# The expert sweep of the second layer partly in a register loop, and longer TensorE warm-up in a two-layer vision tower

## What was changed

`sweep` now puts tiles 8 to 17 of layer 1 into a register loop of 5 rounds with two tiles (6 chunks) each, on TensorE, ScalarE and VectorE; tiles 0 to 7 and 18 to 20 and all of layer 0 stay unrolled. Inside the loop every semaphore value that depends on the tile is computed in registers. For TensorE, VectorE also packs four consecutive expert numbers into one word (base 9); the loop reads one word a round and takes the numbers apart by modulo and division. The unrolled tiles read their expert numbers when they start, no longer two tiles ahead. Packing adds two small VectorE instructions for each layer. The warm-up before the attention goes from 8 to 16 matmuls.

```diff
--- before.py
+++ after.py
@@ -70,6 +70,9 @@
         self.routed = (top * T + E * (SLOTS - 1)) // SLOTS
         self.tiles = self.first + self.routed
         self.experts = E + shared
+        self.start = self.first + (3 if shared else 4)
+
+
         self.a, self.b, self.d = 2 * hid, hid, hid // P * D
         self.cols = self.a + self.b + self.d
 
@@ -253,11 +256,12 @@
         tag_w = sb("tag_w", [P, 2])
         rs = sb("rs", [TP, 4, NT])
         slotf = sb("slotf", [TP, NT])
+        te_pairs = sb("te_pairs", [TP, 24])
         slot = sb("slot", [TP, 2, 2, NT], mybir.dt.uint32)
         chosen = sb("chosen", [TP, NT, E], BF16)
         te = sb("te", [TP, E, 24])
         tef = sb("tef", [TP, 24])
-        tei = sb("tei", [TP, 2, 24], mybir.dt.int32)
+        tei = sb("tei", [TP, 2, 2, 24], mybir.dt.int32)
         rounded = tl[0].up.bitcast(BF16)[:, :, 0:D]
 
         block = ctx.enter_context(nc.Block())
@@ -297,10 +301,22 @@
             if not isinstance(value, int) or value > 0:
                 eng.wait_ge(s, value)
 
-        def sweep(L, step):
-
-
-            for n in range(LAYERS[L].tiles):
+        def sweep(eng, L, step):
+
+
+            lay = LAYERS[L]
+            if L == 0:
+                for n in range(lay.tiles):
+                    step(n, n % 2)
+                return
+            start = lay.start
+            for n in range(start):
+                step(n, n % 2)
+            rounds = (lay.tiles - start - 3) // 2
+            with eng.Fori(0, rounds) as i:
+                for t in range(2):
+                    step(2 * i + (start + t), (start + t) % 2)
+            for n in range(start + 2 * rounds, lay.tiles):
                 step(n, n % 2)
 
 
@@ -643,9 +659,19 @@
                     if isinstance(n, int):
                         if n not in known:
                             known[n] = 0 if n < lay.first else pe.value_load(
-                                tei[0:1, L, n:n + 1], min_val=0, max_val=lay.experts - 1)
+                                tei[0:1, L, 0, n:n + 1], min_val=0, max_val=lay.experts - 1)
                         return known[n]
                     return None
+
+                def four(n):
+                    word = pe.value_load(tei[0:1, L, 1, ds(n - 2, 1)], min_val=0, max_val=lay.experts ** 4 - 1)
+                    digits = []
+                    for _ in range(3):
+                        digits.append(pe.snap(word % lay.experts))
+                        word = pe.snap(word // lay.experts)
+                    return digits + [word]
+
+                in_loop = []
 
                 if L == 0:
                     pe.wait_ge(sem("te_ready0"), 1)
@@ -658,16 +684,20 @@
                 turn_x(0, 0)
 
                 def step(n, par):
-                    recent = [expert(n - b) if n >= b else 0 for b in range(3)]
+                    if isinstance(n, int) and n == lay.first and L == 1:
+                        pe.wait_ge(sem(f"te_ready{L}"), 1)
+                    if isinstance(n, int):
+                        recent = [expert(n - b) if n >= b else 0 for b in range(3)]
+                    else:
+                        if par == lay.start % 2:
+                            in_loop[:] = four(n)
+                        at = 2 + (par - lay.start) % 2
+                        recent = [in_loop[at], in_loop[at - 1], in_loop[at - 2]]
                     e = recent[0]
                     pe.wait_ge(sem("land_used"), 2 * e + 2 * (1 + L * E))
                     for c in range(CH):
                         q = CH * n + c
                         gate_up(n, par, c, e)
-                        if L == 1 and c == 1 and lay.first <= n + 2 < lay.tiles:
-                            if n + 2 == lay.first:
-                                pe.wait_ge(sem("te_ready1"), 1)
-                            expert(n + 2)
                         if c == 0 and not (isinstance(n, int) and n == lay.tiles - 1):
                             turn_x(n + 1, 1 - par)
                         if not isinstance(n, int) or q >= 2:
@@ -676,7 +706,7 @@
                             back = -((c - 3) // CH)
                             down(q - 3, (CH * par + c + 1) % 2, n - back, (par + back) % 2, (c - 3) % CH, recent[back])
 
-                sweep(L, step)
+                sweep(pe, L, step)
                 Q = CH * lay.tiles
                 for q in range(Q - 3, Q):
                     if q >= Q - 2:
@@ -691,7 +721,7 @@
 
 
             pe.wait_ge(sem("h_new"), 2 * NT + 1)
-            warm(7, 8)
+            warm(7, 16)
             transposes(xn, 2)
             pe.wait_ge(sem("ld_attn"), 112)
             for n in range(4 * HA):
@@ -948,7 +978,7 @@
                         if c == CH - 1 and isinstance(n, int) and 2 <= n < lay.first + 2 and lay.first:
                             store(n - 2, par)
 
-                sweep(L, step)
+                sweep(act, L, step)
                 for q in range(CH * lay.tiles - 2, CH * lay.tiles):
                     turned_h(q, q % 2)
                 if L == 0:
@@ -1373,7 +1403,7 @@
 
                 if lay.first == 0:
                     read_tags(0, 0)
-                sweep(L, step)
+                sweep(dve, L, step)
                 use_tags(lay.tiles - 1, (lay.tiles - 1) % 2)
                 for n in range((CH * lay.tiles - 3) // CH, lay.tiles):
                     made(n, n % 2)
@@ -1427,7 +1457,11 @@
                                      start.unsqueeze(2).to_broadcast([TP, E, J]), ALU.is_ge))
                 link(V.tensor_reduce(tef[:, 0:J], tj.rearrange("p e j -> p j e"), AX_X, ALU.add))
                 link(V.tensor_scalar(tef[:, 0:J], tef[:, 0:J], float(lay.experts - E - 1), None, ALU.add))
-                V.tensor_copy(tei[:, L, lay.first:lay.tiles], tef[:, 0:J]).then_inc(sem(f"te_ready{L}"), 1)
+                link(V.tensor_copy(tei[:, L, 0, lay.first:lay.tiles], tef[:, 0:J]))
+
+                link(V.scalar_tensor_tensor(te_pairs[:, 0:J - 1], tef[:, 1:J], float(lay.experts), tef[:, 0:J - 1], ALU.mult, ALU.add))
+                V.scalar_tensor_tensor(tei[:, L, 1, lay.first:lay.tiles - 3], te_pairs[:, 2:J - 1], float(lay.experts ** 2),
+                                       te_pairs[:, 0:J - 3], ALU.mult, ALU.add).then_inc(sem(f"te_ready{L}"), 1)
 
             logits = ps[0:TP, 7, 0:NT * E].rearrange("p (n e) -> p n e", n=NT)
             norm(1, add_state_space)
```

## The program it belongs to

```python
scores = jnp.sqrt(jax.nn.softplus(flat @ gate_w))
_, indices = jax.lax.top_k(scores + gate_bias, 2)
weights = jnp.take_along_axis(scores, indices, axis=1)      # then normalised
y = _expert(flat, w1s, w2s, w3s)                            # shared expert
gate_h = jnp.minimum(jnp.einsum('td,edi->eti', flat, w1), 10.0)
up_h = jnp.clip(jnp.einsum('td,edi->eti', flat, w3), -10.0, 10.0)
out_e = jnp.einsum('eti,eid->etd', jax.nn.silu(gate_h) * up_h, w2)
routed = jnp.einsum('etd,te->td', out_e, combine)
return (y + routed).reshape(B, T, D)
```

## Where the time went without the edit

| | |
|---|---|
| time, median of 3 (lowest to highest) | 515.16 us (512.07 to 518.78) |
| the profiled execution: its time, its span | 518.78 us, 517.0 us |
| PE / PEld / DVE / ACT / POOL busy | 398.3 / 270.4 / 352.6 / 232.6 / 250.9 us |
| instructions in the profile | 8066 |
| instruction queues (q8, q14) | 39 packets, 0.51 MB |
| mixture of layer 1 on TensorE | about 387 to 501 us of the span |

### One profiled run, no edit

One profiled execution on the slowest core, in us unless ns is written; L12 is line 12 of the kernel. 1 busy time (PEld: TensorE's weight loads), 2 busy tenths in 40 slices (PEclk: granted clock), 3 DMA queues, 4 the chain that ended last, 5 costly groups with the idle time before them and its releaser, 6 DMA issues. The chain is left out here.

```text
span 517.0 us, 8066 instructions
## 1 busy us (share of the span) xinstructions
PE 398.3 (77%) x2522; PEld 270.4 (52%) x2549; DVE 352.6 (68%) x772; ACT 232.6 (45%) x546; POOL 250.9 (49%) x183
## 2 busy tenths in 40 slices
PE   3877866767777772499964989697989999999970
PEld 2755523544456551156644743346846666666640
DVE  3567688999998973155654457779676777777752
ACT  3343466424743011166742612131357767676640
POOL 0050057999998913602235999955067911121210
PEclk9968966888989995599996899889699999999985
DMA  8922000230531043341106456480483321111004
GB/s 261 331 82 91 1 1 20 91 112 22 214 113 41 1 148 129 99 162 55 55 32 173 168 174 206 168 294 1 123 307 119 98 80 40 45 38 45 27 16 110
DMA packets 26839, 55.50 MB, mean 107 GB/s; under 512 B 4576, under 2 KB 15872, under 8 KB 26624
## 3 DMA queue, kind: packets, MB, share of 16 engines
q1 hardware_dynamic: 16208, 42.07, 24.5%
q10 hardware_dynamic: 8288, 8.12, 5.8%
q0 software_dynamic: 2304, 4.80, 2.8%
HBM read 48.33 MB, written 10.42 MB: 114 GB/s over the span
## 5 line engine op out<-in xcount | busy, mean ns | idle before, releaser
L397 PE MATMUL ps<-big 128*128 (+8 forms) x1382 | 261.1, 328 | 63.2 <-DVE big L1249 29.7
L397 PEld LDWEIGHTS ps<-big 128*128 128x128 bf16 (+4 forms) x1409 | 144.6, 114 | 136.8 <-issue 44.0
L1083 POOL DMA_INDIRECT by_token<-big,tag_to x28 | 28.0, 998 | 117.2 <-DVE big L1323 74.8
L1047 POOL TENSOR_TENSOR big<-big 128x1536 bf16<-128x1536 f32 (+3 forms) x34 | 71.3, 2098 | 21.8 <-DVE xn L1177 12.0
L1099 POOL TENSOR_TENSOR big<-big 128x1152 f32<-128x1152 f32 x23 | 60.4, 2627 | 40.2 <-DVE big L1249 34.8
L1249 DVE TENSOR_TENSOR_SCAN big<-big,ps 128x576 f32<-128x576 f32 x48 | 64.9, 1353 | 6.3 <-ACT big L868 0.6
L1360 DVE TENSOR_TENSOR big<-ps,big 128x256 bf16<-128x256 f32 x87 | 36.9, 424 | 44.0 <-ACT big L944 44.0
L397 PE MATMUL ps<-big,ident 128*128 128x288 f32 x192 | 58.6, 456 | 0.6 <-DVE big L1282 0.6
L868 ACT ACTIVATE big<-big,negA 128x280 f32<-128x280 f32 x96 | 42.3, 516 | 29.7 <-DVE big L1249 29.7
L944 ACT ACTIVATE big<-ps 128x256 bf16<-128x256 f32 x87 | 33.6, 386 | 46.8 <-DVE ps L1355 35.7
L911 ACT ACTIVATE big<-ps 128x512 bf16<-128x512 bf16 x87 | 52.3, 601 | 3.1 <-PE ps L622 3.1
(11 more groups left out here) (155 smaller groups left out, 415.6 us busy)
## 6 DMA issues: line engine op xcount, KB each, us to landing
big<-in_ex SPq DMA_DIRECT2D x9, 768.0 KB, 5.2
land<-in_ex SPq DMA_DIRECT2D x18, 384.0 KB, 3.2
big<-in_ex SPq DMA_DIRECT2D x9, 576.0 KB, 6.2
big<-in_ex SPq DMA_DIRECT2D x8, 512.0 KB, 3.9
land<-in_ex SPq DMA_DIRECT2D x16, 256.0 KB, 2.7
big<-sorted ACTq DMA_DIRECT2D x31, 129.0 KB, 2.1
big<-in_ex SPq DMA_DIRECT2D x8, 384.0 KB, 4.6
sorted<-in_blank SPq DMA_DIRECT2D x1, 2709.0 KB, 10.8
```

Of the source, the lines that this page charges most:

```text
L397: return nc.tensor.matmul(o_, l, r, start=start, stop=stop)
L1047: link(PV.tensor_tensor(wpair[L][:, e, lo:hi, 0], wf32[L][:, e, lo:hi], wpair[L][:, e, lo:hi, 1], ALU.subtract))
```

## Expected

The prediction took the loop to be bound twice over, by TensorE and VectorE at nearly the same pace. It summed 515.2 + 3 (register arithmetic) + 2.5 (branches) + 0.5 (warm-up) to about 521, shaded to 520 us, range 512 to 532.

## Timing with the edit

Change in run time: +1.0%.

The changed kernel takes 520.64 us (median of 4, 519.63 to 522.0) against 514.43 us before (median of 4, one execution more than in the table of before): 1.0105 times as long, 95% interval 1.0074 to 1.0138, which is 3.8 to 7.1 us more.

What follows compares the result with a forecast made beforehand.

Steps and rivals of the forecast that it cites:

- Nothing to gain in the loop: Loop stretch of 28.90 us: TensorE busy 28.65 us, VectorE's ring about 1.77 us of a 1.93 us chunk; fewer instructions close no gap.
- The size of the loss: Loop on three engines: 3 us of register arithmetic plus 2.5 us of branches, of which part may hide.
- register arithmetic: Before the waits in the loop: mostly hidden behind busy instructions or queued work, 0.1 us exposed a chunk, 3 us over 30.
- five branches: Branch back in each of three programs: about 0.5 us for each of 5 rounds, 2.5 us.
- One value load with six divisions a round sits behind queued matmuls: TensorE's read of expert numbers in each round: stands behind matmuls already queued; no term of its own in the sum.
- The warm-up: Eight more matmuls before the attention: query products at worst about 2.5 us later, about 1.5 us back by full clock; net 0 to plus 1.
- A wrong reading: On the trace: claimed it has no row for a register instruction or a branch; no size given.

## Afterwards

### Why the prediction came out, and which of its steps did not

The forecast was 520 us with a range of 512 to 532, starting from 515.2; it is 520.6, starting from 514.4. The main cause of the loss is serial work in TensorE's queue, which holds back the next matmul for longer than TensorE is ahead. In the changed kernel tiles 8 to 17 of layer 1, which now go through the register loop, take 62.8 us instead of 57.8. A round of two tiles takes 12.43 us instead of 11.55 in the first four of five, 3.5 us together, and 12.32 with the loop on TensorE alone: branch, read of the expert numbers and wait values stand one behind the other at its head. The other 1.5 us lie at the end of the fifth round, where tile 18 reads three expert numbers in a row before its first matmul. Most of that is no cost of the loop: with all tiles unrolled, and the numbers read in the new places, this round was 1.3 us longer than before the change all the same. The unrolled tiles behind it take 0.3 us more for the same reason. With the longer warm-up alone, put into the kernel before, the time was 513.55 against 513.78 us.

*Nothing to gain in the loop.* The forecast said that TensorE was busy for 28.65 of 28.90 us and VectorE's chain of clip, product, rounding and rest nearly closed, so fewer instructions in the program could bring nothing. Right: no unit of the loop became faster in any run.

*The size of the loss.* It was set at 3 us for register arithmetic, 0.1 us on each of 30 chunks, and 2.5 us for five branches, 5.5 together; 5.0 us were measured, and 0.3 us in the tail. The sum was right by luck, as its terms were not. Register arithmetic did not cost something in every chunk of every engine: VectorE's own cost nothing (with it in the loop or unrolled, ScalarE unrolled both times, the ten tiles took 62.42 and 62.39 us), and ScalarE's cost 0.31 us once a tile. The branch and its counter are no cost by themselves: with the loop on TensorE but no reads, a round took 11.55 us, as before the change. The reads of expert numbers were put at nothing, and it is with them that the branch costs 0.77 us a round.

*The step that failed* is "One value load with six divisions a round sits behind queued matmuls". The read does stand behind queued matmuls, but there are not enough of them. In front of the first matmul of a round, TensorE's queue handles counter and branch (0.5 us), reads the word of expert numbers and takes it apart (0.9 us) and makes wait values and addresses (0.3 us). That is 1.7 us, where it was ahead by 1.1. With the branch alone (a round 11.55 us) or the reads alone (11.64 us) the lead covers all or nearly all of it; with both a round takes 12.32 us, against 11.55. The kernel before had no branch, and read one number for each tile in the middle of the tile, two tiles ahead. With the loop on TensorE alone the kernel took 519.12 us. The three reads at tile 18 were not in the forecast at all: 2.2 us from the first of them to the next matmul, of which TensorE was idle for 1.15 with no loop in the kernel.

*What the forecast did not see* is ScalarE. It issues one DMA load for each tile between the rounding copy that VectorE waits for and the silu that VectorE waits for next. Inside the loop four register instructions join that issue, and the silu starts 0.74 us behind the copy instead of 0.44. VectorE waits for 0.31 us of it in every tile. With the loop on ScalarE alone the ten tiles took 60.8 us and the kernel 517.69. The forecast let register arithmetic hide behind instructions of 0.42 us; this piece stands beside a DMA issue of 0.34 us, which alone takes up nearly all of the copy's 0.38 us.

*The two do not add.* 3.0 us by ScalarE and 4.6 by TensorE alone made 5.0 together, and with ScalarE alone unrolled the ten tiles still took 62.4 of the 62.8 us. My first theory, that ScalarE set the pace since VectorE's wait names it, failed on that run. The wait's label named the engine next to VectorE. The rows of ScalarE's own silu in the same list said more: it waited 3.0 us for TensorE's matmuls and 2.1 us for nothing that the profile shows, so both were late.

*The warm-up.* Forecast net 0 to 1 us more; measured 0.2 us less, within the interval of 0.996 to 1.0021. Its parts had the forecast sign: counted from the start of the warm-up, the query products began later (by 0.9 us in the changed kernel, by 0.2 us with the longer warm-up alone, where 2.5 was given at worst), and the stretch that ran at a granted clock of 0.62, a mean between the two levels (1.2 and 2.4 GHz), ran at 1.00 (2.4 GHz). Ahead of it TensorE had idled for 1.56 us before the change and for 0.33 us after it; whether the longer warm-up or the shorter pause raised the clock, no run separates. The 48 products took 11.88 us instead of 13.60, so locally it was a small gain, of which the time shows nothing beyond its noise.

*A wrong reading*: the forecast said that the trace has no row for a register instruction or a branch. It has none in the list of busy groups, but the rows by source line show them, also for the kernel before (380 to 500 us, ns min/median/max):

```profile
L645 PEldq TENSOR_LOAD <-tei x16: 295/302/310, 393.0 to 480.8; - x16
L645 PEldq FUSED_REGOPS  x16: 151/151/151, 393.4 to 481.2; - x16
```

Such a read, some 0.6 us until its number is checked, could have been priced ahead, and three in a row at tile 18 too.

What stays open: the exact overlap of both costs inside a round of the changed kernel, and whether the 1.5 us at tile 18 go away when its three numbers are read earlier; that was not tried beside the loop. With TensorE unrolled and its numbers read two tiles ahead, that round had no cost of its own (12.15 us with ScalarE's loop, as the other four). Nor was the loop put on VectorE alone.

### What to carry to other kernels

An engine's program that is nearly always busy can hide register work only up to its lead. So add up, at one place, everything its queue must do before it can hand over the next instruction (read, decode, branch, wait values), and compare the sum with that lead. Here, with a lead of 1.1 us, a head of 1.1 us cost 0.09 us a round and one of 1.7 us cost 0.77. Put reads of registers in the middle of a tile and a tile or two ahead, as the kernel before did without a gap on TensorE in these tiles, and not at the head of a loop where the branch already stands, nor several in a row. When engines wait for each other in turn, take each out of the change alone and put each in alone: the costs hide behind each other, and the removal of one can look like nothing.

### What the runs showed of the hardware

The branch itself, by source line in the changed kernel, 424 to 480 us (ns min/median/max):

```profile
L316 PEldq COMPARE_BRANCH  x5: 79/218/245, 428.6 to 478.3; - x5
...
L316 ACTq COMPARE_BRANCH  x4: 45/45/58, 431.1 to 468.4; - x4
...
L316 DVEq COMPARE_BRANCH  x4: 56/56/63, 431.7 to 468.9; - x4
```

TensorE's is four to five times as long as the other two engines', and its 79 ns are the one at the loop's end that goes on. The Trainium skill, Advanced Engine Details and Errata, section Control Flow Timing, gives about 108 ns for compare-and-branch; the measurement decides, and it is 45 and 56 ns on ScalarE and VectorE and 218 on TensorE.

With the loop on TensorE alone, the instruction behind the branch started within 0.1 us of the branch's end (a branch at 441.3 of 227 ns, the next instruction at 441.6). The Trainium skill, Runtime: NRT & Kernel Launch, section Instruction fetch mechanics, warns that a taken branch out of the instruction window waits for a fetch. This trace shows no such wait behind the branch, for a loop body of about a hundred matmuls and as many weight loads; within the branch it could be no more than the 0.14 us by which one that is taken (218 ns) is longer than the one that goes on (79 ns). A longer body was not run.
